# Exponentials over three PSUM banks, with p as a ring of 18 banks and outputs in two banks by turns

## The chip, the cores and the metric

The kernel runs on one core of a Trainium2 chip. The metric is the device time of one execution in microseconds; a time is given as the median of several runs. The core has TensorE (matmuls), ScalarE (activations such as the exponential), VectorE, GpSimd, and SyncE, which here issues the DMAs. Matmuls write PSUM: eight banks, each of 512 fp32 columns on 128 partitions.

## The reference

One transformer layer on x of shape (2, 1024, 128): causal attention with 16 heads of 8 features and rotary positions, an output projection, residual and layer norm; then a mixture of eight experts (one shared), again with residual and layer norm. The change lies in the middle of the attention alone:

```python
attn = jnp.einsum('bhqd,bhkd->bhqk', q, k) / math.sqrt(dk)
causal = jnp.triu(jnp.full((T, T), -jnp.inf, dtype=attn.dtype), k=1)
attn = jax.nn.softmax(attn + causal, axis=-1)
scores = jnp.einsum('bhqk,bhkd->bhqd', attn, v)
```

## The kernel before

The kernel is four stages one after the other: `project` (q, k, v), `maxima` (skipped for this data), `attend`, `experts`. Only `attend` (line 528) is changed. Each engine has its own instruction list there, written out by hand, and semaphores join them.

**Items.** The 16 heads are done in four turns (`it`) of four heads (`GH`). A turn goes over the two batches; a batch within a turn is called a unit here, so that there are eight units. A unit has 1024 queries in two chunks of 512 and 1024 keys in eight tiles of 128. What the causal mask leaves of it is packed into nine items (`UNIT`, line 70): an item is 512 columns for each of the four heads, one PSUM bank per head. Items 2, 6 and 8 of a unit hold two pieces (384+128, 256+256 and 384+128 columns), the others one. So there are 72 items of four banks.

**TensorE.** `scores(it, j)` (line 663) makes the four heads' scores of an item with keys on the 128 output rows: one matmul per head and piece, the four heads in four row groups of the array at the same time. It may write once the exponentials that read those banks are done. Behind each `scores` stands `behind` (line 697), which runs `add_pv` of the item two places earlier (line 633: the exponentials p times V, four heads at a time, accumulated in `ps_pv`; item 6's second piece is added with item 7). At the end of a chunk's sum (after items 6 and 8 of each unit) VectorE copies `ps_pv` to `o_sb` (line 791), and TensorE transposes it into `ps_tr` (`turn_out`, line 652, two items later); VectorE then divides by the row sums (lines 797 and 802). The next chunk's first `add_pv` waits for that copy. In the last turn `turn_att` (line 680) and `project_att` (line 689), twice each, already transpose and project the first batch's rows, through `ps_tr`.

**ScalarE.** One `activation(Exp)` (line 734) takes two banks, 1024 columns, from one of three score buffers (`ps_s`, two banks each) and writes half a slot of `p_sb`, which has four slots of one item each. It waits for the two heads' scores, and for a slot to be freed by `add_pv` (`groups_done`). There are 144 of them.

**GpSimd** sets the masked triangles of p to zero (line 773, two heads at a time; items 0, 2, 6, 7 and 8 have such triangles, and items 2, 6 and 8 have two of them), stages V, and adds a bias in the last turn. **SyncE** loads q and k of a unit for the next turn when the scores of that unit are done (`restage`, line 613), and weights between.

PSUM is full: six banks of scores, `ps_pv` and `ps_tr`.

Of the kernel before, what the change touches and what calls it, by code (L numbers as in the profile page):

```python
# [17 lines left out]
F32, BF16 = mybir.dt.float32, mybir.dt.bfloat16  # L18
# [33 lines left out]
S_BUFS, P_SLOTS = 3, 4  # L52
# [28 lines left out]
ITEMS = 2 * B * UNIT_GROUPS  # L81
# [446 lines left out]
def attend(nc, d, m, ctx):  # L528
# [15 lines left out]
    with ExitStack() as own:  # L544
# [28 lines left out]
        with nc.Block() as block:  # L573
            @block.sync
            def _(sp):
# [37 lines left out]
                def restage(it, b):  # L613

                    sp.wait_ge(scores_ready, (it - 1) * ITEMS + (b + 1) * (ITEMS // B))
                    stage_heads(sp, d, m, b, GH, it * GH, b, ctx.staged[b])
# [14 lines left out]
            @block.tensor  # L631
            def _(pe):
                def add_pv(it, j):
                    b = j // UNIT_GROUPS
                    if j in CHUNK_START:
                        pe.wait_ge(evacuated, it * OUTS + CHUNK_START.index(j) + 1)
                        pe.wait_ge(v_staged[b], it + 1)
                    pe.wait_ge(exps_done, it * ITEMS + 2 * j + 2 + S_BUFS)
                    if diagonals(j):
                        pe.wait_ge(masked, it * DIAGONALS + DIAGONAL_BEFORE[j + 1])  # L640
                    adds = UNIT_ADDS[j % UNIT_GROUPS]
                    for n, (own_, c, kt) in enumerate(adds):
                        at, q0, width = place(c, kt)
                        slot = (it * GROUPS + b * UNIT_GROUPS + own_) % P_SLOTS
                        for h in range(GH):
                            mm = pe.matmul(ps_pv[h * VW:(h + 1) * VW, q0:QC], m.v_st[b][:, kt, h, :],  # L646
                                           p_sb[:, slot, h, at:at + width],
                                           start=j in CHUNK_START and n == 0,
                                           stop=j in CHUNK_END and n == len(adds) - 1)
# [12 lines left out]

                def scores(it, j):
                    b = j // UNIT_GROUPS
                    if j % UNIT_GROUPS == 0:
                        pe.wait_ge(ctx.staged[b], it * STAGE + STAGE)
                    pe.wait_ge(exps_done, it * ITEMS + 2 * j + 2)
                    for n, (c, kt) in enumerate(UNIT[j % UNIT_GROUPS]):
                        at, q0, width = place(c, kt)
                        for h in range(GH):  # L670
                            i = 2 * j + h // 2
                            rows = slice(h * ROW_STEP, h * ROW_STEP + FEAT)
                            mm = pe.matmul(ps_s[i % S_BUFS][:, h % 2, at:at + width],  # L673
                                           m.kT[b][rows, kt * P:(kt + 1) * P],
                                           m.qT[b][rows, c * QC + q0:(c + 1) * QC],
                                           start=True, stop=True)
                            if h % 2 and n == len(UNIT[j % UNIT_GROUPS]) - 1:
                                mm.then_inc(scores_ready, 1)

                def turn_att(n):  # L680
                    pe.wait_ge(outs_done, LAST_TURN * OUTS + EARLY + 1)
                    if n:
                        pe.wait_ge(added, n)
                    for t in range(TPC):
                        mm = pe.transpose(ps_tr[:, t * P:(t + 1) * P], m.att[:, n * TPC + t, :],
                                          m.ident_f[:, :])
                    mm.then_inc(att_turned, 1)

                def project_att(n):
                    pe.wait_ge(ctx.late_loaded, ctx.LATE)  # L690
                    pe.wait_ge(att_copied, n + 1)
                    for t in range(TPC):
                        mm = pe.matmul(ps_tr[:, t * C:(t + 1) * C], attT[:, n, t * P:(t + 1) * P],
                                       m.w_proj[:, :], start=True, stop=True)
                    mm.then_inc(projected, 1)

                def behind(it, j, final=False):

                    if 0 <= j - 2 < GROUPS:
                        add_pv(it, j - 2)  # L700
                    if j - OUT_LAG in CHUNK_END:
                        q = CHUNK_END.index(j - OUT_LAG)
                        turn_out(it, q, EARLY if final and q >= EARLY else 0)
                    if final and j in EARLY_AT:
                        turn_att(EARLY_AT.index(j))
                    if final and j - 1 in EARLY_AT:
                        project_att(EARLY_AT.index(j - 1))

                def turn(it, last, final=False):

                    for j in range(GROUPS):
                        scores(it, j)
                        if last is not None:
                            behind(last, GROUPS + j)
                        behind(it, j, final)

                for it in range(NG):
                    turn(it, it - 1 if it else None, it == LAST_TURN)
                for j in range(OUT_LAG):
                    behind(LAST_TURN, GROUPS + j, True)  # L720

            @block.scalar
            def _(act):
                act.nop().then_inc(exps_done, S_BUFS)

                def turn(it):
                    for i in range(ITEMS):
                        j, pair = i // 2, i % 2
                        if pair == 0:

                            shared_slot = (j - P_SLOTS) % GROUPS % UNIT_GROUPS == SHARED_ITEM
                            act.wait_ge(groups_done, it * GROUPS + j + 1 + shared_slot)
                        act.wait_ge(scores_ready, it * ITEMS + i + 1)
                        act.activation(p_sb[:, (it * GROUPS + j) % P_SLOTS, 2 * pair:2 * pair + 2, :],  # L734
                                       ps_s[i % S_BUFS][:, :, :], ACT.Exp, scale=SCALE)\
                            .then_inc(exps_done, 1)

                for it in range(NG):
                    turn(it)

                act.activation(m.std[:, 0:1], m.ones_f[:, 0:1], ACT.Sqrt)

            @block.gpsimd
            def _(pool):
# [5 lines left out]
                def turn(it, more):  # L750
                    for j in range(GROUPS):
                        if j == TPC:
                            pool.wait_ge(groups_done, it * GROUPS + P_SLOTS)
                            stage_v(it, 1)
                        if j == UNIT_GROUPS + TPC and more:
                            pool.wait_ge(groups_done, it * GROUPS + UNIT_GROUPS + P_SLOTS)
# [9 lines left out]
                        if at:  # L766
                            for pair in range(2):

                                pool.wait_ge(exps_done, it * ITEMS + 2 * j + pair + 1 + S_BUFS)
                                pool.sem_inc(mask_turns, 1)  # L770
                                heads = p_sb[:, (it * GROUPS + j) % P_SLOTS, 2 * pair:2 * pair + 2, :]
# [6 lines left out]
                pool.nop().then_inc(groups_done, P_SLOTS)  # L778
# [5 lines left out]
            def _(dve):  # L784
                dve.nop().then_inc(evacuated, 1)
# [3 lines left out]
                def evacuate(it, q):  # L789
                    dve.wait_ge(groups_done, it * GROUPS + CHUNK_END[q] + 1 + P_SLOTS)  # L790
                    dve.tensor_copy(o_sb[:, :], ps_pv[:, :]).then_inc(evacuated, 1)  # L791

                def make_rows(it, q):
                    dve.wait_ge(tr_ready, it * OUTS + q + 1)

                    sums = ps_tr[:, :].rearrange("p (t h w) -> p t h w", t=TPC, h=GH)
# [9 lines left out]
                def early_residual(n):  # L806
# [3 lines left out]
                    dve.tensor_copy(attT[:, n, :], ps_tr[:, :]).then_inc(att_copied, 1)  # L810
                    dve.wait_ge(projected, n + 1)
                    dve.wait_ge(biased, n + 1)
                    dve.tensor_tensor(m.x[:, chunk, :], ps_tr[:, :].rearrange("p (t c) -> p t c", t=TPC),
# [755 lines left out]
```

## Time and profile before

| | |
|---|---|
| time, median of 3 runs | 318.89 us (317.88 to 318.96) |
| the profiled execution's own time | 318.29 us |
| its span, first to last instruction | 316.6 us |
| mean granted TensorE clock | 0.964 |
| TensorE matmuls busy | 265.8 us, 84% of the span |
| ScalarE busy | 207.6 us, 66% |
| GpSimd busy | 156.0 us, 49% |
| VectorE busy | 128.0 us, 40% |

An execution takes 1.7 us more than its span, which lies before the first and after the last instruction. A busy share is a mean over the four stages. The exponentials run from 40.2 us to 181.3 us of the span. Matmuls are pipelined: the start of one group to the start of the next is a better measure of its cost than its busy time.

### The profile page before, as it was taken

Reading aid. Unit: us, or ns where it says so; the run is one execution under the profiler, and the core shown is the slowest. Engines: PE = TensorE matmul, PEld = TensorE weight load, DVE = VectorE, ACT = ScalarE, POOL = GpSimd, SP = SyncE. Lnnn points to the kernel's source line nnn. Section 1 sums busy time; section 2 is a strip of 40 time slices with the busy share of each in tenths; the row PEclk is TensorE's granted clock in tenths of the full one; section 3 lists DMA queues with packets and bytes.
Section 4 is the critical chain, followed back from the end, with each engine's and each line's share of the span. In section 5 each row is a group of like instructions: output and inputs, shape, how many; then the busy total and the mean of one; then the engine's idle time right before and its main releaser. Section 6 shows DMA issues by size and latency. Waiting matters only on the chain. (4 is left out here: it accounts for less than half of the span.)

```text
span 316.6 us, 6090 instructions
## 1 busy us (share of the span) xinstructions
PE 265.8 (84%) x2176; PEld 156.9 (50%) x2176; DVE 128.0 (40%) x383; ACT 207.6 (66%) x272; POOL 156.0 (49%) x271
## 2 busy tenths in 40 slices
PE   4999178788888787887889868999998999999960
PEld 2345112333223232322334346676567999999960
DVE  0699500201102020102012727447533648888880
ACT  2021089999999999999999846542345666566610
POOL 5788431425252432526651400037778734677773
PEclk9999659999999999999999989999999999999996
DMA  5499969735839899403000000001167154000000
GB/s 146 155 378 374 315 229 336 258 115 153 245 96 211 58 232 47 131 0 135 1 2 2 1 2 0 0 19 50 50 114 225 50 153 126 29 24 31 24 9 0
DMA packets 37807, 35.82 MB, mean 113 GB/s; under 512 B 11172, under 2 KB 27431, under 8 KB 37778
## 3 DMA queue, kind: packets, MB, share of 16 engines
q1 hardware_dynamic: 36050, 32.38, 38.6%
q0 software_dynamic: 1728, 3.05, 2.9%
q8 instruction: 19, 0.31, 0.4%
q14 instruction: 10, 0.08, 0.1%
HBM read 20.03 MB, written 15.90 MB: 113 GB/s over the span
## 5 line engine op out<-in xcount | busy, mean ns | idle before, releaser
L734 ACT ACTIVATE p_sb<-ps_s 128x1024 f32<-128x1024 f32 x144 | 135.3, 1052 | 12.7 <-PE ps_s L673 11.5
L773 POOL TENSOR_SCALAR_AFFINE_SELECT p_sb<-p_sb 128x256 f32<-128x256 f32 x128 | 49.8, 407 | 85.5 <-ACT p_sb L734 83.0
L646 PE MATMUL ps_pv<-p_sb,v_st 128*32 128x512 f32 (+3 forms) x768 | 78.3, 503 | 6.9 <-DVE o_sb L791 6.7
L673 PE MATMUL ps_s<-qT,kT 32*128 32x512 f32 (+3 forms) x384 | 37.6, 423 | 19.9 <-ACT p_sb L734 16.6
L673 PEld LDWEIGHTS ps_s<-qT,kT 32*128 32x128 f32 x384 | 17.2, 188 | 61.8 <-ACT p_sb L734 46.9
L791 DVE COPY o_sb<-ps_pv 128x512 f32<-128x512 f32 x16 | 11.0, 686 | 69.4 <-PE ps_pv L646 69.4
L646 PEld LDWEIGHTS ps_pv<-p_sb,v_st 128*32 128x32 f32 x768 | 17.8, 109 | 33.8 <-issue 21.6
L964 POOL DMA_INDIRECT expert_in<-rows,ex_slot_to x16 | 15.6, 972 | 32.4 <-DVE ex_slot_to L1368 27.8
L1233 ACT ACTIVATE v<-w_ug 128x1024 f32 x22 | 23.2, 1056 | 5.5 <-issue 5.5
L996 POOL DMA_INDIRECT out<-ex_normal,ex_ids_to x22 | 23.1, 1048 | 4.5 <-issue 4.5
L1184 ACT ACTIVATE ex_gate<-ps_g 128x512 f32<-128x512 f32 x16 | 9.4, 594 | 23.4 <-PE ps_g L1044 23.4
L1136 PE MATMUL ps_y<-w_d,ex_hT 128*128 x176 | 23.8, 278 | 1.1 <-DVE ex_y L1410 0.6
L797 DVE RECIPROCAL inv<-ps_tr 128x16 f32<-128x16 f32 x16 | 4.1, 258 | 50.7 <-PE ps_tr L659 50.7
L1127 PE MATMUL ps_g<-ex_tileT,v 128*128 128x128 f32 x176 | 23.3, 276 | 0.0
L1127 PE MATMUL ps_u<-ex_tileT,v 128*128 128x128 f32 x176 | 23.2, 275 | 0.0
L1136 PEld LDWEIGHTS ps_y<-w_d,ex_hT 128*128 128x128 f32 x176 | 21.4, 192 | 2.0 <-issue 2.0
L1127 PEld LDWEIGHTS ps_u<-ex_tileT,v 128*128 128x128 f32 x176 | 21.4, 192 | 0.0
L1127 PEld LDWEIGHTS ps_g<-ex_tileT,v 128*128 128x128 f32 x176 | 21.4, 192 | 0.0
L991 POOL TENSOR_TENSOR ex_tile_rstd<-ex_tile_var,half 128x1 f32<-128x1 f32 x22 | 12.4, 565 | 15.8 <-DVE ex_tile_var L1425 14.2
L1286 DVE TENSOR_TENSOR ex_shared_hT<-ps_u,ex_gate 128x512 f32<-128x512 f32 x16 | 10.9, 689 | 20.7 <-PE ps_u L1046 15.2
L1403 DVE TENSOR_TENSOR ex_hT<-ps_u,ex_gate 128x512 f32<-128x512 f32 x22 | 15.2, 691 | 9.7 <-ACT ex_gate L1223 8.6
L1219 ACT ACTIVATE ex_tileT<-ps_xe 128x128 f32<-128x128 f32 x22 | 6.1, 276 | 18.4 <-PE ps_xe L1118 18.4
(146 smaller groups left out, 366.2 us busy)
## 6 DMA issues: line engine op xcount, KB each, us to landing
qT<-q_parts SPq DMA_DIRECT2D x8, 512.0 KB, 4.4
kT<-k_parts SPq DMA_DIRECT2D x8, 512.0 KB, 6.0
q_parts<-parts SPq DMA_DIRECT2D x4, 512.0 KB, 5.3
k_parts<-parts SPq DMA_DIRECT2D x4, 512.0 KB, 6.2
w_ug<-in_L_ffn_Wu SPq DMA_DIRECT2D x1, 1792.0 KB, 10.4
w_ug<-in_L_ffn_Wg SPq DMA_DIRECT2D x1, 1792.0 KB, 10.7
expert_in<-zeros SPq DMA_DIRECT2D x1, 1408.0 KB, 14.9
sums<-zeros SPq DMA_DIRECT2D x1, 1408.0 KB, 15.2
```

The source lines that it names most:

```text
L646: mm = pe.matmul(ps_pv[h * VW:(h + 1) * VW, q0:QC], m.v_st[b][:, kt, h, :], p_sb[:, slot, h, at:at + width], start=j in CHUNK_START and n ...
L673: mm = pe.matmul(ps_s[i % S_BUFS][:, h % 2, at:at + width], m.kT[b][rows, kt * P:(kt + 1) * P], m.qT[b][rows, c * QC + q0:(c + 1) * QC], s ...
L734: act.activation(p_sb[:, (it * GROUPS + j) % P_SLOTS, 2 * pair:2 * pair + 2, :], ps_s[i % S_BUFS][:, :, :], ACT.Exp, scale=SCALE)\
L773: pool.affine_select(out=heads[:, :, a:a + P], in_=heads[:, :, a:a + P], compare_op=ALU.is_ge, fill=0.0, base=0, pattern=[[0, 2], [1, P]], ...
L791: dve.tensor_copy(o_sb[:, :], ps_pv[:, :]).then_inc(evacuated, 1)
L964: pool.indirect_dma_start(out=d.rows[:, :], out_offset=bass.IndirectOffsetOnAxis(ap=slot_to[:, t:t + 1], axis=0), in_=m.rows[:, t, :], in_ ...
L991: pool.tensor_tensor(tile_rstd[:, i:i + 1], tile_var[:, i:i + 1], m.half[:, 0:1], ALU.pow)\
L996: pool.indirect_dma_start(out=d.out_rows, out_offset=bass.IndirectOffsetOnAxis(ap=ids_to[:, i:i + 1], axis=0), in_=normal[:, i % OUT_BUFS, ...
L1127: mm = pe.matmul(bank[par][:, k * P:(k + 1) * P], w_now[:, par, half, k * P:(k + 1) * P], tileT[:, par, :], start=True, stop=True)
L1136: mm = pe.matmul(ps_y[:, 0, :], hT[:, par, k * P:(k + 1) * P], m.w_d[:, expert_of(e_before), k, :].rearrange("p e n -> p (e n)"), start=k ...
L1233: act.activation(w_now[:, par, :, :], m.w_ug[:, of, :, :].rearrange("p e h n -> p (e h) n"), ACT.Copy).then_inc(w_copied, 1)
L1403: dve.tensor_tensor(hT[:, par, :], ps_u[par][:, :], gate[:, par, :], ALU.mult)\
```

## The change

The scores lie in two buffers of three banks (`TRIPLE`), filled bank by bank without regard to items: triple t is banks 3t to 3t+2 of the 288, and a unit is 12 triples. One exponential takes a triple, 1536 columns; there are 96. `p_sb` becomes a ring of 18 banks. On TensorE, `scores(t)` makes the three matmuls of first pieces and then those of second pieces; what stood behind an item (`behind`) now runs as an event after the first triple t that is at least `MASK_LAG` = 3 triples past the one with the last bank of the item whose `add_pv` it holds. The transposes of `turn_out` come ahead of that `add_pv`, no longer behind it. The outputs accumulate in two banks by turns; a chunk's transposes go back into the bank that it was summed in, and a chunk's first `add_pv` waits for the rows of the chunk before the previous one (`outs_done`), no longer for the copy of the previous one. The projection of the last turn goes through `ps_pv1`, so the last chunk's first `add_pv` waits for it (`added`). `early_residual` on VectorE reads `ps_early` in place of `ps_tr`; `evacuate` copies `ps_pv[q % 2]`. The diff, cut to its core (lines that only take the new names, in `restage`, `turn_att`, `project_att`, GpSimd's and VectorE's lists, are left out):

```diff
-S_BUFS, P_SLOTS = 3, 4
+S_BUFS, TRIPLE, RING = 2, 3, 18
+MASK_LAG = 3
...
+TRIPLES = NG * B * UNIT_GROUPS * GH // TRIPLE
+UNIT_TRIPLES = UNIT_GROUPS * GH // TRIPLE
+def triple_of(bank):
+    return bank // TRIPLE
...
-        ps_s = [pb(f"ps_s{i}", [P, 2, QC]) for i in range(S_BUFS)]
-        ps_pv = pb("ps_pv", [P, QC])
-        ps_tr = pb("ps_tr", [P, QC])
-        p_sb = own.enter_context(nc.sbuf_tensor("p_sb", [P, P_SLOTS, GH, QC], F32))
+        ps_s = [pb(f"ps_s{i}", [P, TRIPLE, QC]) for i in range(S_BUFS)]
+        ps_pv = [pb(f"ps_pv{i}", [P, QC]) for i in range(2)]
+        ps_early = ps_pv[1]
+        p_sb = own.enter_context(nc.sbuf_tensor("p_sb", [P, RING, QC], F32))
...
                 def add_pv(it, j):
                     b = j // UNIT_GROUPS
+                    q = next(n for n, end in enumerate(CHUNK_END) if j <= end)
                     if j in CHUNK_START:
-                        pe.wait_ge(evacuated, it * OUTS + CHUNK_START.index(j) + 1)
+                        pe.wait_ge(outs_done, it * OUTS + q)
+                        if it == LAST_TURN and q == OUTS - 1:
+                            pe.wait_ge(added, EARLY)
                         pe.wait_ge(v_staged[b], it + 1)
-                    pe.wait_ge(exps_done, it * ITEMS + 2 * j + 2 + S_BUFS)
+                    pe.wait_ge(exps_done, triple_of((it * GROUPS + j) * GH + GH - 1) + 1 + S_BUFS)
...
-                def turn_out(it, q, early=0):
-                    pe.wait_ge(outs_done, it * OUTS + q + 1)
-                    if early:
-                        pe.wait_ge(added, early)
-                    pe.wait_ge(evacuated, it * OUTS + q + 2)
+                def turn_out(it, q):
+                    pe.wait_ge(evacuated, it * OUTS + q + 1)
                     for t in range(TPC):
-                        mm = pe.transpose(ps_tr[:, t * P:(t + 1) * P], o_sb[:, t * P:(t + 1) * P],
+                        mm = pe.transpose(ps_pv[q % 2][:, t * P:(t + 1) * P], o_sb[:, t * P:(t + 1) * P],
                                           m.ident_f[:, :])
...
+                def scores(t):
+                    banks = range(t * TRIPLE, (t + 1) * TRIPLE)
+                    unit = banks[-1] // (UNIT_GROUPS * GH)
+                    if t % UNIT_TRIPLES == 0:
+                        pe.wait_ge(ctx.staged[unit % B], unit // B * STAGE + STAGE)
+                    pe.wait_ge(exps_done, t + 1)
+                    for n in range(2):
+                        for bank in banks:
+                            b, h, pieces = unit % B, bank % GH, UNIT[bank // GH % UNIT_GROUPS]
+                            if n >= len(pieces):
+                                continue
+                            c, kt = pieces[n]
+                            at, q0, width = place(c, kt)
                             rows = slice(h * ROW_STEP, h * ROW_STEP + FEAT)
+                            mm = pe.matmul(ps_s[t % S_BUFS][:, bank % TRIPLE, at:at + width],
                                            m.kT[b][rows, kt * P:(kt + 1) * P],
                                            m.qT[b][rows, c * QC + q0:(c + 1) * QC],
                                            start=True, stop=True)
+                    mm.then_inc(scores_ready, 1)
...
                 def behind(it, j, final=False):
+                    if j - OUT_LAG in CHUNK_END:
+                        turn_out(it, CHUNK_END.index(j - OUT_LAG))
                     if 0 <= j - 2 < GROUPS:
                         add_pv(it, j - 2)
-                    if j - OUT_LAG in CHUNK_END:
-                        q = CHUNK_END.index(j - OUT_LAG)
-                        turn_out(it, q, EARLY if final and q >= EARLY else 0)
...
+                def event(e):
+                    it, j = divmod(e, GROUPS)
+                    if it:
+                        behind(it - 1, GROUPS + j, it == NG)
+                    if it < NG:
+                        behind(it, j, it == LAST_TURN)
+                e = 0
+                for t in range(TRIPLES):
+                    scores(t)
+                    while e < NG * GROUPS and triple_of((e - 2) * GH + GH - 1) + MASK_LAG <= t:
+                        event(e)
+                        e += 1
+                for e in range(e, NG * GROUPS + OUT_LAG):
+                    event(e)
...
+                for t in range(TRIPLES):
+                    freed = (t + 1) * TRIPLE - 1 - RING
+                    if freed >= 0:
+                        item = freed // GH
+                        pv_of = item + (item % UNIT_GROUPS == SHARED_ITEM)
+                        act.wait_ge(groups_done, pv_of + 1)
+                    act.wait_ge(scores_ready, t + 1)
+                    at = t * TRIPLE % RING
+                    act.activation(p_sb[:, at:at + TRIPLE, :], ps_s[t % S_BUFS][:, :, :], ACT.Exp, scale=SCALE)\
+                        .then_inc(exps_done, 1)
...
-                                pool.wait_ge(exps_done, it * ITEMS + 2 * j + pair + 1 + S_BUFS)
+                                bank = (it * GROUPS + j) * GH + 2 * pair
+                                pool.wait_ge(exps_done, triple_of(bank + 1) + 1 + S_BUFS)
```

## Rows read from the trace of the kernel before

**Rows 1.** Page, costliest groups: ... count | busy us, mean ns | idle before, its end.

```profile
L734 ACT ACTIVATE p_sb<-ps_s 128x1024 f32<-128x1024 f32 x144 | 135.3, 1052 | 12.7 <-PE ps_s L673 11.5
...
L646 PE MATMUL ps_pv<-p_sb,v_st 128*32 128x512 f32 (+3 forms) x768 | 78.3, 503 | 6.9 <-DVE o_sb L791 6.7
```

**Rows 2.** Stretches: us, busy us (x) of PE, PEld, DVE, ACT, POOL; PEclk; DMA.

```profile
39.30:47.80 8.50, 6.15 (x36) 1.79 (x36) 0.00 (x0) 6.88 (x8) 3.00 (x8) 0.50 0.69 237
...
64.00:81.50 17.50, 14.50 (x153) 5.13 (x154) 2.39 (x6) 16.92 (x18) 6.56 (x18) 1.00 0.49 145
```

**Rows 3.** Instructions of line 734: least/median/most ns, first to last start.

```profile
L734 ACT ACTIVATE p_sb<-ps_s x144: 1018/1045/1129, 40.2 to 180.3; 128x1024 f32<-128x1024 f32 x144
```

**Rows 4.** Timeline of ScalarE, attention: start us, us, ..., count [idle before <-releaser].

```profile
40.20 5.88 ACT L734 ACTIVATE p_sb<-ps_s 128x1024 f32<-128x1024 f32 x6 [6.85 <-PE ps_s L673]
46.74 16.92 ACT L734 ACTIVATE p_sb<-ps_s 128x1024 f32<-128x1024 f32 x18 [0.66 <-PE ps_s L673]
64.06 17.09 ACT L734 ACTIVATE p_sb<-ps_s 128x1024 f32<-128x1024 f32 x18 [0.40 <-PE ps_s L673]
...
168.26 5.99 ACT L734 ACTIVATE p_sb<-ps_s 128x1024 f32<-128x1024 f32 x6 [0.40 <-PE ps_s L673]
174.83 3.96 ACT L734 ACTIVATE p_sb<-ps_s 128x1024 f32<-128x1024 f32 x4 [0.58 <-PE ps_s L673]
179.37 1.94 ACT L734 ACTIVATE p_sb<-ps_s 128x1024 f32<-128x1024 f32 x2 [0.58 <-PE ps_s L673]
```

**Rows 5.** The same timeline, the stretch from 83.6 to 96.5 alone.

```profile
83.57 12.94 ACT L734 ACTIVATE p_sb<-ps_s 128x1024 f32<-128x1024 f32 x14
```

**Rows 6.** Groups of instructions by line and form, ScalarE: a copy of 512 columns.

```profile
L346 ACT ACTIVATE xT<-ps_x 128x512 f32<-128x512 f32 x4 | 2.4, 597 | 16.9 <-PE ps_x L303 16.9
```

**Rows 7.** Timeline of TensorE at the end of a unit, 57 to 64 us.

```profile
57.67 1.50 PE L646 MATMUL ps_pv<-p_sb,v_st 128*32 128x512 f32 x16
59.09 0.51 PE L673 MATMUL ps_s<-qT,kT 32*128 32x512 f32 x4
59.53 1.07 PE L646 MATMUL ps_pv<-p_sb,v_st 128*32 128x384 f32 x16
60.53 0.66 PE L659 MATMUL ps_tr<-ident_f,o_sb 128*128 128x128 f32 x4
61.12 0.51 PE L673 MATMUL ps_s<-qT,kT 32*128 32x384 f32 x8
62.46 1.07 PE L646 MATMUL ps_pv<-p_sb,v_st 128*32 128x512 f32 x8 [0.84 <-DVE o_sb L791]
63.46 0.51 PE L673 MATMUL ps_s<-qT,kT 32*128 32x512 f32 x4
```

**Rows 8.** Timeline of TensorE at the start of the attention, 41 to 46 us.

```profile
41.28 0.80 PE L673 MATMUL ps_s<-qT,kT 32*128 32x512 f32 x4 [1.17 <-ACT p_sb L734]
43.25 0.80 PE L673 MATMUL ps_s<-qT,kT 32*128 32x384 f32 x8 [1.17 <-ACT p_sb L734]
43.98 1.94 PE L646 MATMUL ps_pv<-p_sb,v_st 128*32 128x512 f32 x8
45.84 0.80 PE L673 MATMUL ps_s<-qT,kT 32*128 32x512 f32 x4
```

**Rows 9.** Timeline of TensorE in the last turn, 173 to 175 us.

```profile
173.14 1.16 PE L693 MATMUL ps_tr<-w_proj,attT 128*128 128x128 f32 x8
174.23 0.51 PE L673 MATMUL ps_s<-qT,kT 32*128 32x256 f32 x8
```

**Rows 10.** Timeline of all engines at the end of the attention, 181 to 187 us.

```profile
181.47 0.79 POOL L773 TENSOR_SCALAR_AFFINE_SELECT p_sb<-p_sb 128x256 f32<-128x256 f32 x2 [0.15 <-ACT p_sb L734]
...
184.61 0.68 DVE L791 COPY o_sb<-ps_pv 128x512 f32<-128x512 f32 x1
...
185.43 0.63 PE L659 MATMUL ps_tr<-ident_f,o_sb 128*128 128x128 f32 x4 [1.36 <-DVE o_sb L791]
...
186.39 0.29 DVE L802 TENSOR_TENSOR att<-ps_tr,inv 128x128 f32<-128x128 f32 x1
```

More of the change, by code:

```diff
@@ L643, in add_pv @@
                         at, q0, width = place(c, kt)
-                        slot = (it * GROUPS + b * UNIT_GROUPS + own_) % P_SLOTS
+                        bank = (it * GROUPS + b * UNIT_GROUPS + own_) * GH
                         for h in range(GH):
-                            mm = pe.matmul(ps_pv[h * VW:(h + 1) * VW, q0:QC], m.v_st[b][:, kt, h, :],
-                                           p_sb[:, slot, h, at:at + width],
+                            mm = pe.matmul(ps_pv[q % 2][h * VW:(h + 1) * VW, q0:QC], m.v_st[b][:, kt, h, :],
+                                           p_sb[:, (bank + h) % RING, at:at + width],
                                            start=j in CHUNK_START and n == 0,
@@ L692, in project_att @@
                     for t in range(TPC):
-                        mm = pe.matmul(ps_tr[:, t * C:(t + 1) * C], attT[:, n, t * P:(t + 1) * P],
+                        mm = pe.matmul(ps_early[:, t * C:(t + 1) * C], attT[:, n, t * P:(t + 1) * P],
                                        m.w_proj[:, :], start=True, stop=True)
@@ L707, in behind @@
                         project_att(EARLY_AT.index(j - 1))
[L709 to L720, printed above, removed]
+                def event(e):
[12 more added lines that the diff above has]
+                    event(e)
             @block.scalar
@@ L724, in _ @@
                 act.nop().then_inc(exps_done, S_BUFS)
[L726 to L739, printed above, removed]
+                for t in range(TRIPLES):
[8 more added lines that the diff above has]
+                        .then_inc(exps_done, 1)
                 act.activation(m.std[:, 0:1], m.ones_f[:, 0:1], ACT.Sqrt)
@@ L752, in turn @@
                         if j == TPC:
[L753 removed]
+                            if it:
+                                pool.wait_ge(groups_done, it * GROUPS)
                             stage_v(it, 1)
                         if j == UNIT_GROUPS + TPC and more:
[L756 removed]
+                            pool.wait_ge(groups_done, it * GROUPS + UNIT_GROUPS)
                             stage_v(it + 1, 0)
@@ L767, in turn @@
                             for pair in range(2):
-                                pool.wait_ge(exps_done, it * ITEMS + 2 * j + pair + 1 + S_BUFS)
+                                bank = (it * GROUPS + j) * GH + 2 * pair
+                                pool.wait_ge(exps_done, triple_of(bank + 1) + 1 + S_BUFS)
                                 pool.sem_inc(mask_turns, 1)
-                                heads = p_sb[:, (it * GROUPS + j) % P_SLOTS, 2 * pair:2 * pair + 2, :]
+                                heads = p_sb[:, bank % RING:bank % RING + 2, :]
                                 for a in at:
@@ L789, in evacuate @@
                 def evacuate(it, q):
-                    dve.wait_ge(groups_done, it * GROUPS + CHUNK_END[q] + 1 + P_SLOTS)
-                    dve.tensor_copy(o_sb[:, :], ps_pv[:, :]).then_inc(evacuated, 1)
+                    dve.wait_ge(groups_done, it * GROUPS + CHUNK_END[q] + 1)
+                    dve.tensor_copy(o_sb[:, :], ps_pv[q % 2][:, :]).then_inc(evacuated, 1)
                 def make_rows(it, q):
                     dve.wait_ge(tr_ready, it * OUTS + q + 1)
-                    sums = ps_tr[:, :].rearrange("p (t h w) -> p t h w", t=TPC, h=GH)
+                    sums = ps_pv[q % 2][:, :].rearrange("p (t h w) -> p t h w", t=TPC, h=GH)
                     dve.reciprocal(m.inv[:, :, :], sums[:, :, :, DK]).then_inc(inverted, 1)
@@ L809, in early_residual @@
                     dve.wait_ge(att_turned, n + 1)
-                    dve.tensor_copy(attT[:, n, :], ps_tr[:, :]).then_inc(att_copied, 1)
+                    dve.tensor_copy(attT[:, n, :], ps_early[:, :]).then_inc(att_copied, 1)
                     dve.wait_ge(projected, n + 1)
                     dve.wait_ge(biased, n + 1)
-                    dve.tensor_tensor(m.x[:, chunk, :], ps_tr[:, :].rearrange("p (t c) -> p t c", t=TPC),
+                    dve.tensor_tensor(m.x[:, chunk, :], ps_early[:, :].rearrange("p (t c) -> p t c", t=TPC),
                                       m.x[:, chunk, :], ALU.add).then_inc(added, 1)
```

19 lines of the change are left out of this document (2 added, 17 removed).

## The prediction, made before the changed kernel was run

> **What bounds the kernel now.** I read first the costliest groups. The exponentials lead them: 144 of 1024 columns, busy 135.3 us [rows 1]. The attention is the only stage changed, so I then read its stretches. In 64.0 to 81.5 ScalarE is busy 16.92 of 17.50 us and TensorE 14.50 [rows 2]: ScalarE sets the pace, with TensorE close behind. The timeline of ScalarE shows where the rest goes: one wait on the scores in each unit (0.40 us idle), two of 0.58 in the last turn, and one of 0.66 at the start [rows 4], where the granted clock is 0.50, the lower level of 1.2 GHz [rows 2].
>
> Prices of ScalarE: 14 exponentials without a wait take 12.94 us [rows 5], the first of them 1.02 [rows 3], so one more costs (12.94 - 1.02) / 13 = 0.917 us. From 40.20 to 181.31 (179.37 + 1.94) [rows 4] are 141.1 us. The stream needs 143 x 0.917 + 1.02 = 132.1, so 9.0 us are stalls: from 40.20 to 64.06, 23.86 less 24 x 0.917 = 1.9; from 64.06 to 168.26, six units of 17.37 against 18 x 0.917 = 16.50, 0.87 each, 5.2 in all; from 168.26 to 181.31, 13.05 less 11.1 = 1.95.
>
> Prices of TensorE, from start to start: scores 0.44 (59.09 to 59.53); `add_pv` 1.00 for an item of 512 columns, in one piece (62.46 to 63.46) or two (59.53 to 60.53), and 1.42 for item 7 with item 6's piece, 768 columns (57.67 to 59.09), so about 0.58 for item 6's other 256; transposes of a chunk 0.59 (60.53 to 61.12) [rows 7]; a projection 1.09 [rows 9]. A unit costs 9 x 0.44 + (7 x 1.00 + 1.42 + 0.58) + 2 x 0.59 = 14.1 us of TensorE against 16.5 of ScalarE.
>
> **The change, part by part.**
>
> *Wider exponentials.* The trace has none of 1536 columns. 512 columns take 0.597 us [rows 6] and 1024 take 1.018 to 1.02 [rows 3, 5]: 512 more cost 0.42 to 0.43. A triple then costs 0.917 + 0.425 = 1.342, and 96 take 128.8 us in place of 132.0: **-3.2 us**. The upper bound is 1.5 x 0.917 = 1.375, with no fixed cost saved; the lower is 1.33. I take 1.342, since the step from one bank to two shows no cost of a bank's border. The trace puts the fixed cost of one more exponential at 0.917 - 2 x 0.425 = 0.07 us.
>
> The Trainium skill ("ScalarE: Activation LUTs", What ACT_TABLE_LOAD costs) gives 186 ns + 0.833 ns per column for an activation with immediate operands, overlapping its neighbour by 93. An estimate by that page is 0.093 us saved for each of 48 exponentials, -4.5 us; the rows show less, and I go by the rows.
>
> *TensorE per unit.* Twelve triples of scores in place of nine items. Three heads in three row groups are not in the trace; four at once take 0.44 [rows 7]. At least a single matmul's stream stays, so I take 0.44; the upper bound, if a mixed triple's second pieces ran behind the first, is 0.44 + 0.22 (half a stream) in six of twelve. A unit then costs TensorE 12 x 0.44 + 9.0 + 1.18 = 15.5 us, against 16.1 of ScalarE (12 x 1.342). TensorE's spare time falls from 2.4 to 0.6 us a unit: this is where the gain can be lost.
>
> *Slack.* Scores of triple t+1 may start when exponential t-1 ends: 0.06 after it (40.20 + 1.02 to 41.28) [rows 3, 4, 8]. ScalarE can start 0.60 after the scores did (63.46 to 64.06) [rows 4, 7], and is due 1.342 - 0.10 after that end (one starts 0.10 before the last has ended, 1.02 against 0.917). Slack: 1.24 - 0.66 = 0.59 us.
>
> *Unit ends.* The wait of a chunk's first `add_pv` for the copy is removed: 6.7 us in all on TensorE, 0.84 at each place [rows 1, 7]. What is late next is TensorE's own work. Two steps in a row cost 0.44 + 1.42 and 0.44 + 0.59 + 1.00, 3.89 us, where ScalarE takes 2.68: 1.21 late, less 0.59 of slack, a stall of 0.62. A triple without an event (one in four) recovers 0.9. Then the second chunk's transposes cost another 2.03 step and stalls of some 0.2. Together 0.8 a unit where it was 0.87: seven unit ends **-0.5 us**.
>
> *Last turn.* Two `turn_att` and two `project_att` fall on steps that run 2.03, 0.44, 2.53, 2.03 and 2.53 us, 9.56 in all, against 5 x 1.342 = 6.71. No slack is left, so 2.85 us of stalls where 1.95 was: **+0.9 us**.
>
> *Start.* The first `add_pv` moves behind the fifth triple of scores, and costs 1.86 at the lower clock, with 0.73 for scores (43.25 to 43.98 to 45.84) [rows 8]: one step of 2.59 against 1.342, less what is left of the slack, 0.3, and some 0.4 more until the clock rises. About 1.3, against 1.9 less the 0.7 of the first unit's end that this stretch holds: **+0.1 us**.
>
> *Tail.* Item 8's four masked selections now all follow the last exponential: 2 x 0.79, after 0.16 (181.31 to 181.47) [rows 10]. Then signal 0.1, `add_pv` 1.07 [rows 7], copy 0.68 and 0.07 ahead of it, 0.14 to the transposes, and 1.25 (185.43 to 186.68) [rows 10]: 5.05 us, against 186.68 - 181.31 = 5.37 now, where the copy at 184.61 stood behind the chunk before. **-0.3 us**.
>
> *At nothing, under cover.* `add_pv` comes one triple of slack behind its masks: four selections after one exponential (items 2 and 8) need 0.16 + 1.58 + 0.1 and have 1.342 + 0.06 + 0.44 = 1.84 from that exponential's end; if they were 0.1 late, TensorE and the next scores behind it would take it from their 0.59. The ring: exponential t needs a bank whose `add_pv` ran two triples of scores earlier. The new wait on `outs_done` has scores, transposes and `add_pv` ahead of it, 2 us, and needs 0.60 + 0.70 after the transposes; queued behind it are the next scores, and ScalarE behind these. The wait on `added` stands after the last scores. SyncE's `restage` waits for the same scores as before and has a whole unit of cover.
>
> Sum: -3.2 - 0.5 + 0.9 + 0.1 - 0.3 = -3.0 us. On the profiled execution, 318.29, that is 315.3; the median of the runs lies 0.6 above it, which gives 315.9. I forecast **315.8 us**.
>
> **The rivals.** About 0.5%, 1.6 us, is what a measurement of this kernel can tell from no change.
>
> (a) *TensorE becomes the bound, slower.* If three row groups are less well packed, each triple's scores cost more. TensorE is late in about eight of a unit's twelve steps, so each 0.01 us costs 0.6 us over eight units. At 0.49 the gain is gone; from about 0.52 the kernel is slower by over 0.5%. At 0.55 (the bound of 0.66 in half the triples) it takes 315.8 + 6.6 = 322.4. For it: the spare time of 0.6 a unit, and six triples with pieces of unlike width. Against: today's two-piece items, 384 + 128 columns in eight matmuls, still take 0.44. Chance 0.09.
>
> (b) *No fixed cost is saved*, 1.375 a triple: the stream gives back 3.2, and the late steps lose about 1.7 of stalls to the slower ScalarE: 317.3. Against: rows 3, 5 and 6. Chance 0.10.
>
> (c) *The clock rises later.* It was at the lower level through the attention's first 8.5 us, in which TensorE was busy 6.15 [rows 2]; the change takes work out of just this stretch, as the first `add_pv` moves from 43.98 to some 45.1. Each further step with `add_pv` at that level costs 2.59 - 1.342 = 1.25. Two more: 318.3. Against: once `add_pv` runs TensorE is busy without a break, as it was before the clock rose. Chance 0.12. The Trainium skill ("TensorE: Matmul & The Clock Gate", Part 1: The HAM clock gate) has the throttled state as the default, which activity releases; the trace agrees, with 0.50 in that stretch and 1.00 in 64.0 to 81.5 [rows 2].
>
> (d) *The unit ends stall no more*, since the copy's wait was their cause and the ring lets TensorE run ahead: 7 x 0.8 more, 310.2. Against: two score buffers let TensorE run only one triple ahead. Chance 0.07.
>
> **How the numbers follow.** The forecast holds 0.62, at 313.5 to 317.6 for the unknown prices (0.57 of it under 317.3). Faster: 0.57 + 0.07 of (d) + 0.04 of (b) = 0.68; the same: 0.05 + 0.06 + 0.12 = 0.23; slower: (a), 0.09. The range of 312.8 to 318.6 takes in the forecast, (b) and (c) and leaves out (a) and (d).
>
> **What would show it.** Starts of exponentials 1.34 us apart where none waits; three matmuls of scores in 0.44; a stall of about 0.6 once a unit, and 2.8 us of stalls in the last turn; no wait of `ps_pv` on the copy; 5 us from the last exponential to the last division. A step of scores above 0.50, or the lower clock past 50 us, would make it wrong.

## The result, and the profile after

The kernel before took 319.38 us in the median of 20 runs made beside the changed one, the changed kernel 318.14 us: a ratio of 0.9953, 95% interval 0.9933 to 0.9972. In a second set of runs it was 317.72 against 318.99, 0.9959 [0.9934, 0.9984]. So the change gains 1.2 to 1.5 us, at most half of the 3.0 forecast; the median lies inside the range. All times compared are of the faster of two states in which this program runs; two of e1's twelve runs below, at 321.7 and 321.9 us, were in the slower one and are left out. The profiled execution took 318.43 us, with a span of 316.7.

The page's costliest groups of the changed kernel (columns as in [rows 1]):

```profile
L749 ACT ACTIVATE p_sb<-ps_s 128x1536 f32<-128x1536 f32 x96 | 131.8, 1467 | 18.1 <-PE ps_s L686 18.1
...
L658 PE MATMUL ps_pv<-p_sb,v_st 128*32 128x512 f32 (+3 forms) x768 | 80.7, 517 | 0.9 <-POOL p_sb L786 0.9
L686 PE MATMUL ps_s<-qT,kT 32*128 32x512 f32 (+3 forms) x384 | 48.7, 430 | 16.4 <-ACT p_sb L749 12.2
```

The wait of `ps_pv` for the copy is gone (6.7 us in [rows 1]), yet ScalarE now idles 18.1 us for scores where it idled 11.5 (7.6 and 6.9 of these ahead of the first exponential). Its timeline shows where:

```profile
40.59 6.82 ACT L749 ACTIVATE p_sb<-ps_s 128x1536 f32<-128x1536 f32 x5 [7.64 <-PE ps_s L686]
48.21 1.45 ACT L749 ACTIVATE p_sb<-ps_s 128x1536 f32<-128x1536 f32 x1 [0.80 <-PE ps_s L686]
50.87 1.45 ACT L749 ACTIVATE p_sb<-ps_s 128x1536 f32<-128x1536 f32 x1 [1.21 <-PE ps_s L686]
53.46 9.51 ACT L749 ACTIVATE p_sb<-ps_s 128x1536 f32<-128x1536 f32 x7 [1.14 <-PE ps_s L686]
64.35 1.45 ACT L749 ACTIVATE p_sb<-ps_s 128x1536 f32<-128x1536 f32 x1 [1.38 <-PE ps_s L686]
66.41 16.42 ACT L749 ACTIVATE p_sb<-ps_s 128x1536 f32<-128x1536 f32 x12 [0.60 <-PE ps_s L686]
83.33 16.42 ACT L749 ACTIVATE p_sb<-ps_s 128x1536 f32<-128x1536 f32 x12 [0.51 <-PE ps_s L686]
...
167.98 5.57 ACT L749 ACTIVATE p_sb<-ps_s 128x1536 f32<-128x1536 f32 x4 [0.52 <-PE ps_s L686]
...
181.41 1.45 ACT L749 ACTIVATE p_sb<-ps_s 128x1536 f32<-128x1536 f32 x1 [1.06 <-PE ps_s L686]
```

From 66.41 on, one wait a unit, as forecast. Ahead of it stand four waits that answer to the single one of 0.66 in [rows 4]. Busy times of four stretches of the changed kernel (columns as in [rows 2]) show the reason:

```profile
39.70:54.00 14.30, 12.03 (x70) 4.44 (x74) 0.00 (x0) 10.26 (x8) 2.92 (x8) 0.50 0.83 278
54.10:60.80 6.70, 5.71 (x56) 1.80 (x49) 0.57 (x1) 6.70 (x6) 2.65 (x7) 1.00 0.28 86
60.90:64.20 3.30, 3.30 (x21) 0.99 (x17) 0.02 (x1) 2.07 (x2) 1.79 (x5) 0.50 0.90 284
83.33:100.26 16.93, 15.48 (x155) 5.97 (x152) 2.49 (x7) 16.42 (x12) 6.37 (x17) 1.00 0.69 181
```

The granted clock stays at 0.50, the level of 1.2 GHz, through 14.3 us of the attention (8.5 in [rows 2]), and falls back to it once more at 60.9. TensorE's timeline has the price, from start of scores to start of scores:

```profile
44.78 0.80 PE L686 MATMUL ps_s<-qT,kT 32*128 32x512 f32 x3 [0.55 <-ACT p_sb L749]
45.51 1.93 PE L658 MATMUL ps_pv<-p_sb,v_st 128*32 128x512 f32 x8
47.37 0.80 PE L686 MATMUL ps_s<-qT,kT 32*128 32x512 f32 x3
48.10 1.94 PE L658 MATMUL ps_pv<-p_sb,v_st 128*32 128x512 f32 x8
49.96 0.80 PE L686 MATMUL ps_s<-qT,kT 32*128 32x512 f32 x3
...
54.96 0.50 PE L686 MATMUL ps_s<-qT,kT 32*128 32x256 f32 x4
55.40 1.06 PE L658 MATMUL ps_pv<-p_sb,v_st 128*32 128x512 f32 x8
56.39 0.50 PE L686 MATMUL ps_s<-qT,kT 32*128 32x512 f32 x4
```

A step of scores and `add_pv` takes 2.59 us at the lower level (47.37 to 49.96) and 1.43 at the full one (54.96 to 56.39); ScalarE needs 1.34.

### The profile page after: what moved, and what is told of

Read it like the earlier page. It is cut to its first block and busy times, and to the rows that moved or that the text cites. A ratio compares the mean times of both kernels' runs of the same rounds, so it can differ in the third digit from the quotient of the medians.

```text
span 316.7 us, 6042 instructions
## 1 busy us (share of the span) xinstructions
PE 276.0 (87%) x2176; PEld 163.7 (52%) x2176; DVE 128.6 (41%) x383; ACT 204.1 (64%) x224; POOL 154.5 (49%) x271
## 5 line engine op out<-in xcount | busy, mean ns | idle before, releaser
L749 ACT ACTIVATE p_sb<-ps_s 128x1536 f32<-128x1536 f32 x96 | 131.8, 1467 | 18.1 <-PE ps_s L686 18.1
L786 POOL TENSOR_SCALAR_AFFINE_SELECT p_sb<-p_sb 128x256 f32<-128x256 f32 x128 | 48.2, 406 | 88.9 <-ACT p_sb L749 88.9
L658 PE MATMUL ps_pv<-p_sb,v_st 128*32 128x512 f32 (+3 forms) x768 | 80.7, 517 | 0.9 <-POOL p_sb L786 0.9
L686 PE MATMUL ps_s<-qT,kT 32*128 32x512 f32 (+3 forms) x384 | 48.7, 430 | 16.4 <-ACT p_sb L749 12.2
L686 PEld LDWEIGHTS ps_s<-qT,kT 32*128 32x128 f32 x384 | 24.9, 194 | 64.5 <-ACT p_sb L749 46.5
L975 POOL DMA_INDIRECT expert_in<-rows,ex_slot_to x16 | 15.5, 971 | 30.4 <-DVE ex_slot_to L1379 25.8
L808 DVE RECIPROCAL inv<-ps_pv 128x16 f32<-128x16 f32 x16 | 4.1, 257 | 36.0 <-PE ps_pv L668 36.0
```

What stands on the lines that cost most here:

```text
L658: mm = pe.matmul(ps_pv[q % 2][h * VW:(h + 1) * VW, q0:QC], m.v_st[b][:, kt, h, :], p_sb[:, (bank + h) % RING, at:at + width], start=j in C ...
L686: mm = pe.matmul(ps_s[t % S_BUFS][:, bank % TRIPLE, at:at + width], m.kT[b][rows, kt * P:(kt + 1) * P], m.qT[b][rows, c * QC + q0:(c + 1) ...
L749: act.activation(p_sb[:, at:at + TRIPLE, :], ps_s[t % S_BUFS][:, :, :], ACT.Exp, scale=SCALE)\
L786: pool.affine_select(out=heads[:, :, a:a + P], in_=heads[:, :, a:a + P], compare_op=ALU.is_ge, fill=0.0, base=0, pattern=[[0, 2], [1, P]], ...
L975: pool.indirect_dma_start(out=d.rows[:, :], out_offset=bass.IndirectOffsetOnAxis(ap=slot_to[:, t:t + 1], axis=0), in_=m.rows[:, t, :], in_ ...
```

## The experiments

The theory (C) was that the lower clock at the start ate the missing half; the first rival, that the start of a double-buffered pipeline costs this whatever the clock. Each ratio is against the kernel before in the same call, with medians of 319.38 us for the first row, 318.90 for e1 to e4, and 318.99 for e5 to e10. The ratios are not the quotients of the medians, and the two differ by up to 0.8 us here, so a difference of less than 1 us between two rows tells nothing. The last column is the time from the first exponential to the last division in the one profiled execution; the kernel before has 146.48 there.

| run | runs | median us | ratio [95%] | mean granted clock, median of runs | attention us |
|---|---|---|---|---|---|
| changed kernel | 20 | 318.14 | 0.9953 [0.9933, 0.9972] | 0.956 | 147.21 |
| e7, the same again | 12 | 317.72 | 0.9959 [0.9934, 0.9984] | 0.9565 | 144.31 |
| e1, filled | 10 | 317.41 | 0.9969 [0.9937, 1.0001] | 0.974 | 144.31 |
| e2, fourth row group | 10 | 315.07 | 0.9905 [0.9874, 0.9936] | 0.963 | 144.54 |
| e8, filled more | 6 | 315.08 | 0.9887 [0.9845, 0.9930] | 0.984 | 143.75 |
| e10, before, filled | 12 | 318.06 | 0.9960 [0.9935, 0.9986] | 0.985 | 145.21 |
| e5, before, two output banks | 6 | 313.41 | 0.9817 [0.9785, 0.9849] | 0.965 | 140.69 |
| e4, pairs | 6 | 313.31 | 0.9830 [0.9793, 0.9867] | 0.9615 | 140.12 |
| e3, transposes moved | 6 | 312.45 | 0.9823 [0.9785, 0.9861] | 0.961 | 140.46 |
| e6, moved, fourth group, spaced | 6 | 315.33 | 0.9874 [0.9837, 0.9911] | 0.9565 | 141.77 |
| e9, moved and filled more | 6 | 311.77 | 0.9751 [0.9706, 0.9796] | 0.985 | 139.09 |

The kernel before has a mean clock of 0.962 to 0.963 in the median of its runs.

**e1, filled.**

```diff
+                fill(3)
                 pe.wait_ge(greatest, 1)
...
+                fill(2)
...
                     scores(t)
+                    fill({1: 2, 2: 1, 3: 1, 7: 1, 11: 1}.get(t, 0))
```

> The changed kernel with matmuls into banks that nobody reads at that time, put where TensorE stands idle ahead of the attention and in its first triples (three of 512 columns before the bound of the scores, two behind it, two at the start of the maxima stage, six of 128 columns behind triples 1, 2, 3, 7 and 11); the outputs are the same. Theory C (the missing 1.5 to 2 us are the lower clock in the first stretch): the granted clock is 1.00 from about 41 us on, the first twelve exponentials start 1.34 us apart without the stalls of 0.94, 1.32, 1.24 and 1.55 us, the stretch from first exponential to last division shrinks from 147.2 to about 143, and the kernel is about 4 us faster than the changed one in its profile, some 3 us on the median (about 0.98 of the kernel before). Rival B (the start costs the same whatever the clock, since two score buffers and a first add_pv behind the fifth triple have to fill up): the stalls at triples 5 to 7 stay above 0.8 us each, and the time stays within 1 us of the changed kernel's (0.995).

The time is that of the changed kernel, as the rival has it: 0.3 us under e7 by the median, and no better by the ratio. But the theory was not tried. The clock held past 33.6 us, where it fell in the changed kernel's profile, then fell at 43.5 and came back at 50.3; stalls of 1.05 and 1.03 us ahead of triples 5 and 6 stayed, with `add_pv` at the lower level.

**e8, filled more, and e10, the same in the kernel before.** In place of the small matmuls one of 512 columns behind each of triples 1, 2 and 3 (e10: behind items 0 and 1), and one, not two, in the maxima stage.

```diff
-                    fill({1: 2, 2: 1, 3: 1, 7: 1, 11: 1}.get(t, 0))
+                    fill({1: 1, 2: 1, 3: 1}.get(t, 0))
```

> The changed kernel with matmuls whose results nobody reads: three of 512 columns before the bound of the scores, two behind it, one at the start of the maxima stage, and one of 512 columns behind each of triples 1, 2 and 3 (in place of the six of 128 columns of the first such run, in which the clock still fell at 43.5 us). The outputs are the same. Theory C (the clock at the start is what was missing): no stretch at the lower clock between 40 and 55 us, stalls at triples 4 to 6 under 0.3 us in sum, the attention 142 to 142.5 us from first exponential to last division against 147.2 and 144.3 in the two profiles of the changed kernel; the median 314.5 to 316.5, as the stage behind differs by up to 3 us from run to run. Rival B (the start costs what it costs): stalls of 2 us in the first unit stay, attention over 144.

> The kernel before with the same added matmuls (behind its first two items, into the bank of the transposes). Theory C: its own first stretch at the lower clock costs little, 1.2 us of stalls in the first four items, so it gains 0.5 to 1.5 us; with it the whole change is then worth about the 3 us of the forecast (e8 against this run, 1.5 to 4 us). Rival (a kernel gains from such matmuls whatever it does with the scores): it gains as much as the changed kernel does, 2 us or more.

ScalarE's timeline in e8, then its stretches:

```profile
40.20 20.25 ACT L765 ACTIVATE p_sb<-ps_s 128x1536 f32<-128x1536 f32 x15 [7.60 <-PE ps_s L696]
60.96 16.41 ACT L765 ACTIVATE p_sb<-ps_s 128x1536 f32<-128x1536 f32 x12 [0.51 <-PE ps_s L696]
...
111.76 15.07 ACT L765 ACTIVATE p_sb<-ps_s 128x1536 f32<-128x1536 f32 x11 [0.52 <-PE ps_s L696]
128.20 1.45 ACT L765 ACTIVATE p_sb<-ps_s 128x1536 f32<-128x1536 f32 x1 [1.37 <-PE ps_s L696]
```

```profile
33.00:40.00 7.00, 5.09 (x18) 1.77 (x16) 2.25 (x5) 0.00 (x0) 2.00 (x3) 1.00 1.01 369
40.00:54.00 14.00, 13.45 (x104) 4.34 (x98) 0.00 (x0) 13.80 (x11) 3.52 (x10) 1.00 0.84 281
...
124.80:128.10 3.30, 3.30 (x21) 1.02 (x14) 0.00 (x0) 2.03 (x2) 2.05 (x6) 0.50 0.82 273
```

Fifteen exponentials run without a wait: with the clock at 1.00 the start costs nothing, and rival B falls. The attention took 143.75 us in this profile, over the 142.5 forecast, as the clock fell for once in its middle, at 124.8, and cost 1.53 us (128.20). The two kernels with the same filling differ by 315.08 - 318.06 = -2.98 us, by the ratios 2.3: with the clock at the start alike, the change is worth about the forecast's 3.0, though six runs of e8 leave this uncertain by over 1 us. The profiles agree: without the one fall the attention of e8 is 142.2 us against 145.21 in e10. The kernel before gains 0.9 by the filling, the changed one 2.6 to 3.1 (by the ratios 1.3, and 2.1 to 2.3).

**e7, the changed kernel again.**

> The changed kernel as it is, for a second profile and on one chip with the others. Theory C1 (three row groups keep the lower clock for longer): again a first stretch at the lower clock past 52 us or a second one before 70 us, mean granted clock of the runs mostly under 0.960, median 317 to 319. Rival (the first profile was a chance): the clock rises before 50 us for good, and the attention lasts some 143.5 us from first exponential to last division.

Between the two. Stretches of its profile, and, as the last line, one of the kernel before:

```profile
39.40:49.90 10.50, 8.29 (x41) 2.78 (x41) 0.00 (x0) 8.27 (x6) 2.87 (x8) 0.50 0.70 223
50.00:63.00 13.00, 11.88 (x129) 4.84 (x126) 1.57 (x4) 12.27 (x9) 4.54 (x12) 1.00 0.75 257
184.50:207.90 23.40, 21.17 (x133) 14.48 (x134) 12.80 (x54) 15.59 (x31) 0.00 (x0) 0.93 0.00 1
...
186.70:210.10 23.40, 21.59 (x141) 16.07 (x142) 13.28 (x53) 15.70 (x31) 0.01 (x1) 0.93 0.01 1
```

The clock rose at 49.9 for the rest of the attention, which took 144.31 us, with 2.1 us of stalls at the start (5.0 in the first profile, outside the unit's end). But it fell at 200.1, in the experts stage, and that stage with the end took 131.98 us, against 128.89 in the first profile. The kernel before has such a fall too, at 187.7, and took 129.87 us there. So in this execution the attention gained 2.2 us, and the untouched stage behind it took 2.1 back. How much is lost, and where, changes from run to run; the median of the runs' mean clock is again 0.9565.

**e2, a fourth row group.**

```diff
...
                     mm.then_inc(scores_ready, 1)
+                    if t < UNIT_TRIPLES - 1:
+                        h = 3 - t % 4
+                        rows = slice(h * ROW_STEP, h * ROW_STEP + FEAT)
+                        if t:
+                            pe.wait_ge(filled, t)
+                        pe.matmul(ps_pv[1][:, :], m.kT[0][rows, 0:P], m.qT[0][rows, 0:QC], start=True, stop=True)\
+                            .then_inc(filled, 1)
```

> The changed kernel with a fourth matmul of 512 columns, in the row group that a triple leaves out, beside the scores of triples 0 to 10, into the second output bank, which is not in use then. Theory C1 (three row groups in place of four keep TensorE at the lower clock for longer): the clock rises at 44 to 49 us as in the kernel before, does not fall again, and the time is 2.5 to 4 us under the changed kernel's. Theory C2 (what counts is only when add_pv begins): the clock rises past 50 us as in the changed kernel, time within 1 us of it.

The median is 2.6 us under e7 (3.1 under the first row; by the ratios 1.5 to 1.7) and the mean clock is that of the kernel before, as C1 says. Its profile does not bear C1 out: the clock rose at 49.8, which is 10.3 us after the first exponential against 9.7 in e7, 2.3 us of stalls stayed at the start, and the attention is no shorter. The profile's higher mean comes from elsewhere: the low stretch began at 36.1 (32.9 in e7), ahead of the first added matmul at 38.6, and there was none in the experts stage. And e6, with the same matmuls, has 0.9565. That three row groups in place of four are the reason is not shown.

**e3, the transposes moved** to triples without an event.

```diff
...
                     scores(t)
+                    if t in OUT_TRIPLES:
+                        turn_out(*divmod(OUT_TRIPLES[t], OUTS))
```

> The changed kernel with the transposes of a chunk taken out of the two heavy steps at a unit's end and put behind the scores of the triples that carry no event (triples 3 and 7 of the next unit); the last chunks stay. By the sum of TensorE's steps a unit end then is 0.44 + 1.42 and 0.44 + 1.00 against 2 x 1.34, late by 0.6 less 0.59 of slack, so the stall of 0.67 falls to 0.0 to 0.15 and the unit from 16.92 to about 16.5 us: 2 to 3 us faster than the changed kernel in all. Rival (the stall comes from a wait, for the copy or the rows of a chunk, not from TensorE's own steps): the stall stays at 0.6 or comes back at the moved place, time within 1 us of the changed kernel's.

The stall at a unit's end fell from 0.81 to 0.28 us: it was TensorE's own steps and no wait. The median is 5.3 to 5.7 us lower (by the ratios some 4.2), more than the 3 us at most of the expectation. In its profile the clock was up at 47.6:

```profile
39.00:47.60 8.60, 6.39 (x34) 2.23 (x38) 0.00 (x0) 7.21 (x6) 2.65 (x7) 0.50 0.68 227
47.70:60.00 12.30, 11.19 (x116) 4.00 (x112) 0.69 (x1) 12.01 (x10) 4.15 (x11) 1.00 0.94 300
```

Through the whole first unit TensorE's list here is the changed kernel's, so this is a third sample of its start. The clock rose 8.1 us after the first exponential, where it took 13.5 and 9.7 us in the two profiles of the changed kernel (7.6 in the kernel before), and the start's stalls are 1.3 us, where they were 5.0 and 2.1.

**e4, pairs.** `S_BUFS, TRIPLE` 3, 2 and `MASK_LAG` 4.

> The changed kernel with two banks to an exponential and three score buffers, as before, but with the ring, the two output banks and the order of the change (lag of four pairs). Scores then come in 144 groups of two matmuls. If a group of scores costs TensorE the same 0.44 us whether two, three or four row groups run in it, a unit is 18 x 0.44 + 10.2 = 18.1 us of TensorE, over the 16.5 of ScalarE, and the kernel is about 8 us slower than the changed one (some 326 us). Rival (the cost goes by the number of matmuls): 14.1 us of TensorE, ScalarE at 16.5 sets the pace, and it takes within 2 us of the kernel before.

It was 4.4 to 4.8 us faster than the changed kernel, not 8 slower. TensorE's timeline shows what I had missed:

```profile
106.48 0.64 PE L658 MATMUL ps_pv<-p_sb,v_st 128*32 128x256 f32 x8
107.06 0.50 PE L686 MATMUL ps_s<-qT,kT 32*128 32x512 f32 x2
107.88 0.50 PE L686 MATMUL ps_s<-qT,kT 32*128 32x512 f32 x2 [0.32 <-ACT p_sb L749]
108.31 1.50 PE L658 MATMUL ps_pv<-p_sb,v_st 128*32 128x512 f32 x16
109.74 0.51 PE L686 MATMUL ps_s<-qT,kT 32*128 32x512 f32 x4
110.18 0.66 PE L668 MATMUL ps_pv<-ident_f,o_sb 128*128 128x128 f32 x4
```

Two pairs of one item stand in different row groups. When TensorE is late, both buffers are free, and the two run together (x4, 0.44 us, 109.74 to 110.18); only when it has time do they run apart. The Trainium skill ("TensorE: Matmul & The Clock Gate", Part 3: Packing small matmuls, The mechanism) has matmuls of different row groups overlap, and this row agrees. Triples have little of this. In the changed kernel the two triples at a unit's end that no event parts take 0.72 us together, in place of 0.88:

```profile
65.79 0.79 PE L686 MATMUL ps_s<-qT,kT 32*128 32x384 f32 x9
66.51 1.07 PE L658 MATMUL ps_pv<-p_sb,v_st 128*32 128x512 f32 x8
```

The others stand between events or waits and take 0.44 each. e4 differs from the changed kernel in the width of an exponential, the number of score buffers and the lag at once; which of them decides was not tried apart.

**e5, two output banks alone**, in the kernel before, with the transposes ahead of the `add_pv` as in the change.

```diff
...
                     if j in CHUNK_START:
-                        pe.wait_ge(evacuated, it * OUTS + CHUNK_START.index(j) + 1)
+                        pe.wait_ge(outs_done, it * OUTS + q)
...
-                            mm = pe.matmul(ps_pv[h * VW:(h + 1) * VW, q0:QC], m.v_st[b][:, kt, h, :],
+                            mm = pe.matmul(ps_pv[q % 2][h * VW:(h + 1) * VW, q0:QC], m.v_st[b][:, kt, h, :],
```

> The kernel before with one part of the change alone: outputs accumulate in two banks by turns, a chunk's transposes go back into its own bank and stand ahead of the add_pv, and a chunk's first add_pv waits for the rows of the chunk before the previous one. Exponentials stay at 1024 columns, p in four slots, 144 exponentials from three buffers. Theory W (the removed wait for the copy was what stalled the unit ends of the kernel before, and the wide exponentials gave this back to TensorE): the stall of 0.84 us a unit falls to under 0.15, the last turn keeps its 1.95, and the kernel is about 5.5 to 6 us faster than before (some 313), which is also faster than the whole change. Rival (the ring of 18 banks and the longer lag are what made the pairs of the last run fast): unit ends keep 0.5 us or more, the gain is under 2.5 us.

ScalarE's timeline in it:

```profile
41.79 5.88 ACT L733 ACTIVATE p_sb<-ps_s 128x1024 f32<-128x1024 f32 x6 [6.74 <-PE ps_s L673]
48.33 122.86 ACT L733 ACTIVATE p_sb<-ps_s 128x1024 f32<-128x1024 f32 x132 [0.66 <-PE ps_s L673]
171.78 3.96 ACT L733 ACTIVATE p_sb<-ps_s 128x1024 f32<-128x1024 f32 x4 [0.58 <-PE ps_s L673]
176.32 1.94 ACT L733 ACTIVATE p_sb<-ps_s 128x1024 f32<-128x1024 f32 x2 [0.58 <-PE ps_s L673]
```

132 exponentials in one run; a unit's end stalls 0.19 us in place of 0.84. Theory W holds: this part alone is worth 5.6 us, and pairs with ring and lag (e4) add nothing to it. With the wide exponentials, ring and lag on top it is 317.72, 4.3 us slower; the attention takes 144.31 us there (e7), 140.69 here.

**e6, moved, fourth group, spaced.**

```diff
...
+                    if t == TRIPLES - 5:
+                        turn_att(0)
...
```

> The changed kernel with three edits: the fourth row group beside the scores of triples 0 to 10, the chunks' transposes behind event-free triples, and the early projection of the last turn spread out (the first transposes of attention rows behind the scores of triple 91, the second pair one event later, so that its projection falls behind the last scores). By the sum of steps: unit ends 0.29 us of stall in place of 0.81, and in the last turn two steps of 2.53 and 2.03 are left, 1.4 us of stalls in place of 3.4, with up to 0.6 us more in the tail. Against the run with moved transposes (312.45) it should be 0.5 to 2 us faster, 310.5 to 312. Rival (the second projection delays the tail by as much): no faster than 312.

The rival holds. The last unit's stalls fell from 3.36 to 2.53 us, not to 1.4, and the tail rose from 4.94 to 6.11. The start had 2.3 us of stalls against 1.3 in e3's profile; and the clock fell at 198.5, in the experts stage, as it did there in seven of the other profiles, e3's among them (180.8).

**e9, moved and filled more.**

> The same added matmuls together with the transposes of a chunk behind event-free triples. Theory C and the sum of TensorE's steps: first unit under 0.4 us of stalls, unit ends 0.29, the last turn 3.4; attention 139 to 139.5 us, median 310.5 to 312.5, the fastest of all so far. Rival (the added matmuls cost as much as the clock gives): no faster than the 312.45 of the moved transposes alone.

The fastest, 311.77 us, and faster than both kernels: no stall in the first unit, 0.29 a unit behind it, 139.09 us for the attention, 1.4 less than in e3. The medians of e9 and e3 differ by 0.7 us, which is not clear of noise with six runs each, so the rival on the time is not ruled out.

## Why the prediction was wrong

The step that failed is *Start*. It put +0.1 us on the start of the attention, taking the clock to rise about when it had risen before. In the first profile the start cost 3.8 us more than in the kernel before: 25.8 us from 40.59 to 66.41, less 15 x 1.343 and 0.7 for the unit's end, is 5.0, where it was 1.2. In the second it cost 0.9 more. The same list at the start of e3 cost 0.2 more, near the forecast, so *Start* needed a range of several us and got a number. That the clock rises late was rival (c), at 0.12, and its 318.3 is near the median measured. It happened in both profiles, and the first had a second low stretch that (c) did not name, at 60.9. The two profiled low stretches in mid attention (60.9 here, 124.8 in e8) both set in at item 7's `add_pv`, behind the triple without an event and item 6's narrow one.

That the stalls at the start are the lower clock is shown: 2.59 us a step there, 1.43 at the full clock, and none left in e8. That this is what the median lacks is likely and not exactly shown. By the runs' mean clock, the changed kernel spends 2 x (0.963 - 0.956) x 317 = 4.4 us more at the lower level than the kernel before; at 2.59 us a step against 1.34 that is up to 2.1 us lost, by an estimate from these rows, where 1.5 to 1.8 are missing. Filled alike, the two kernels differ by 2.98 us (e8, e10), or 2.3 by the ratios. And the stage behind, which the prediction put at nothing, took 1.0 us less than in the kernel before in the first profile and 2.1 more in the second. Why the clock rises later stays open: three profiles of the same list gave 13.5, 9.7 and 8.1 us, so part of it is chance; the later first `add_pv` and the row group less were not told apart.

The other terms, in the first profile: a wide exponential adds 1.343 us ((20.25 - 1.45) / 14 in e8), forecast 1.342, for -3.1 (-3.2). The five units from 83.33 to 167.98 take 16.93 each, so unit ends stall 0.81 where 0.87 was, -0.4 (-0.5). The last turn, from 167.98 to the last exponential's end at 182.86, loses 14.88 - 9 x 1.343 - 0.1 = 2.7 where 1.95 was: +0.7 (+0.9). The tail is 4.94 us in place of 5.37: -0.4 (-0.3). Together -3.2, against -3.1 without *Start*: these stalls stand where they were forecast.

Rival (a) named TensorE's spare time as where the gain can be lost. The scores of a triple took 0.44 as assumed, so (a) did not happen; but e5 shows that the unit-end term of -0.5 was the sum of two large ones: 7 x (0.87 - 0.19) = -4.8 for the second output bank, and 7 x (0.81 - 0.19) = +4.3 given back by the rest of the change. Pairs with the same ring and output banks (e4) keep the unit ends under 0.1 us, so this is the price of the triples with their two buffers, and more than the 3.1 they save. Rival (d), that the ends stall no more, was nearly right for narrow exponentials alone. Rival (b) falls by 1.343.

## What to carry to other kernels

When a change takes away a wait and adds work on the engine that waited, price the two apart and try them apart: here the first alone was worth about four times the whole. A wider instruction saves its fixed cost (0.07 us each) on one engine, but fewer and larger buffers can take from the engine that fills them the freedom to catch up. Where a stage begins at TensorE's lower clock, price its first steps at that level, and give a range for when the clock rises: one list took 8.1 to 13.5 us here.

## What the hardware showed

TensorE stayed at the lower level while it was working without a break: from 44.78 on, scores and `add_pv` follow each other with no gap in the changed kernel, and the clock was 0.50 until 54.05; in the kernel before it rose at 47.8, within its second `add_pv`; its first was at 43.98 [rows 8].

Stages that the change does not touch move a time by as much as the change does. The stage behind, from the last division to the end, took 128.89 and 131.98 us in two profiles of one kernel. 1.7 us of that have built up by its first scatter to the experts (22.48 and 24.18 us from the last division), past the low stretch at 200.1; the rest comes among its later tiles, and its cause was not looked for. Every profile ends with 5.9 to 7.3 us at the lower level. Of the twelve, the four with no other low stretch in that stage took 128.9 to 129.5 us there, the eight with one more 129.9 to 132.0. The first exponential began between 39.5 and 42.7 us. So one profile's attention can be compared with another's, and one profile's whole time hardly.
